# First attention: mask and maximum fused per head on VectorE, the subtraction of the maximum shared between GpSimd and ScalarE

## The chip, the cores and the metric

One core of a Trainium2 chip runs the whole program. The metric is the device time of one execution in microseconds, the median of several runs. Engines are named as in the profile: PE is TensorE (PEld its weight loads), DVE is VectorE, ACT is ScalarE, POOL is GpSimd, SP is SyncE.

## What is computed

Four layers follow each other on an activation of 8 sequences x 128 tokens x 256 features in float32: a grouped attention over a context, a non-local block, two long-head cross attentions with an MLP, and a self and a cross attention with an MLP. The change touches the first alone:

```python
q = hidden_state @ Wq + bq
k = encoder_hidden_state @ Wk + bk
v = encoder_hidden_state @ Wv + bv
q = q.reshape(b, l, KVH, GROUPS, HD).transpose(0, 2, 3, 1, 4)
...
scores = jnp.einsum('bkgld,bksd->bkgls', q, k) * scale
scores = scores + encoder_attention_mask[:, :, None, :, :]
attn = jax.nn.softmax(scores, axis=-1)
out = jnp.einsum('bkgls,bksd->bkgld', attn, v)
...
out = out @ Wo + bo
x = out + hidden_state
```

It has 32 query heads of 8 features in 8 key heads; each of 8 sequences has 128 queries and 128 keys. A normalisation over the features follows.

## The kernel before, in words

`short_head_attention` (line 748) runs the first attention as one block in which each engine has its own instruction stream, ordered by hand and tied to the others by semaphores. The only call stands at line 1937, with `multiply` False, so the mask is added and the branches for `multiply` don't run.

The work is cut into 64 groups g. A group is four heads of one sequence: a tile of 128 queries x (4 heads x 128 keys), 128 x 512 in float32, one PSUM bank. Four groups (j = 0 to 3) make a round r, two rounds a sequence, 16 rounds in all. The stages of a group:

- POOL `stage` (line 845): the keys of a sequence are repeated and masked into the head rows, two multiplications of 128 x 512 for each sequence, two sequences ahead.
- PE `scores(r)` (L904): four matmuls of 32 rows write the four banks of a round. It waits until DVE has masked all four groups of the round before (`masked_done`, 4 r), since the banks are the same.
- DVE `apply_mask(g)` (L1052): adds the mask while it copies a bank into the SBUF tile `masked`, of which there are eight (`NM`).
- DVE `maximum(g)` (L1058): the negated maximum of each of the four heads into `nmax`.
- POOL `subtract_max(g)` (L863): adds `nmax` to `masked` in place.
- ACT `exponents(g)` (L989): one exponential of the whole group into `probs`.
- PE `turn(g)` (L913): four transposes into a bank; ACT `evict_probs(g)` (L995) copies it into `probsT`; PE `values(g)` (L922): eight products with the values, which also give the sum of the exponentials.
- Once a round ACT `evict_results(r)` (L1000) copies the four groups' values, PE `turn_back(r)` (L931) transposes them, and DVE `normalise(r)` (L1065, L1070) divides by the sums. Once a sequence PE `turn_heads` (L939), ACT `evict_heads` (L1006), PE `out_product` (L947) and DVE `add_out` (L1083) follow.

PE and ACT go in steps s = 0 to 79. In step s PE issues, in this order, scores(s/4 + 1) if s is a multiple of 4, turn(s), values(s - 1), and, where they are due, turn_back, turn_heads and out_product; scores(0) comes ahead of step 0. In step s ACT issues exponents(s), then evict_results where due (s = 4 r + 5), evict_probs(s - 1) and evict_heads. An engine that waits holds up all that is behind it. DVE takes the masks and maxima of a round interleaved by hand, then normalise(r - 2) and add_out. POOL takes the four subtractions of a round and then, in round 1, `before.pool_bias` (L618: the output bias is added to all of x), after every second round `stage` for a later sequence, and in rounds 4 to 9 a part of `pool_split_first` (L1144, L1146: weights of the next layer are split in two).

The last attention, a function of its own with groups of the same shape, has its exponentials in another form (L2276): four instructions of 128 x 128 for each group, with the negated maximum as bias.

Of the kernel before, what the change touches and what calls it, by code (L numbers as in the profile page):

```python
# [17 lines left out]
ALU = mybir.AluOpType  # L18
ACT = mybir.ActivationFunctionType
X = mybir.AxisListType.X  # L20

P = 128
B = 8
S = 128
# [68 lines left out]
def load_weights(env, sp, a, weights, sem):  # L93
    for name, dst in weights.items():
# [23 lines left out]
FREE_VECTORS = ["L0_xattn_bo", "L0_xattn_gamma", "L0_xattn_beta", "L2_xattn_bo1", "L2_xattn_bo2",  # L118
                "L2_xattn_b_fc2", "L3_xattn_b_ao", "L3_xattn_b_co", "L3_xattn_b2"]
KV_HEADS, GROUP, HD0 = 8, 4, 8  # L120
HD3 = 16


# [621 lines left out]
            dve.tensor_scalar(self.env.bq_scaled[name][:, :], vector, float(HD3) ** -0.5, None, ALU.mult)  # L745


def short_head_attention(env, name, heads, hd, kv_heads, mask, per_sequence, multiply,
                         head_mask, q_all, k_all, v_all, w_o, v_bias, before, late=None,
                         ahead=None, norm_after=None, parts_ready=False, pool_after=None):  # L750

# [5 lines left out]
    TILES, ROWS = 4, 32  # L757
    NG = heads // 4
# [2 lines left out]
    GROUPS = B * NG  # L761
    SHARE = ROWS // hd
    W = 32
    NM = 5 if multiply else 8
    with ExitStack() as stack:
        sb = env.scoped(stack)
        masked = sb(name + "_masked", [P, NM, 4, S])
        probs = sb(name + "_probs", [P, 4, 4, S])
        group_mask = sb(name + "_group_mask", [P, SHARE])
        keys = sb(name + "_keys", [P, 2, KC, SHARE, S])  # L770
        shift = None if not multiply else sb(name + "_shift", [P, mask.shape[1], S])
        nmax = sb(name + "_nmax", [P, NM, 4])
        probsT = sb(name + "_probsT", [P, 4, 4 * S])
        results = sb(name + "_results", [P, 2, 4 * S])
# [4 lines left out]
        mask_made = env.sem(name + "_mask_made")  # L779
        staged = env.sem(name + "_staged")  # L780
        scores_up = [env.sem(f"{name}_scores_up{j}") for j in range(TILES)]
        masked_done = env.sem(name + "_masked")
        shifted = env.sem(name + "_shifted")
        max_done = env.sem(name + "_max")
        exp_done = env.sem(name + "_exp")
# [8 lines left out]
        heads_turned_out = env.sem(name + "_heads_turned_out")  # L794
        out_up = env.sem(name + "_out_up")
        added = env.sem(name + "_added")
        shift_done = env.sem(name + "_shift_done")
        late = LateParameters(env, late, YB) if late else None
        if ahead:
            ahead = Norm(env, sb, name + "_ahead", ahead[0], ahead[1], 1e-5, SB, like=before.norm, halves=(0,))  # L800
# [42 lines left out]
        @block.gpsimd  # L843
        def _(pool):
            def stage(b):
                for j in range(TILES):
                    wait(pool, scores_up[j], (b - 1) * RPS)
                for c in range(KC):
                    pool.tensor_tensor(keys[:, b % 2, c, :, :],
                                       k_all[:, c, b * S:(b + 1) * S].unsqueeze(1).to_broadcast([P, SHARE, S]),  # L850
                                       group_mask[:, :].unsqueeze(2).to_broadcast([P, SHARE, S]), ALU.mult)\
                        .then_inc(staged, 1)

            def add_shift(g):
                b = g // NG if per_sequence else 0
                pool.wait_ge(masked_done, g + 1)
                pool.tensor_tensor(masked[:, g % NM, :, :], masked[:, g % NM, :, :],
                                   shift[:, b, :].unsqueeze(1).to_broadcast([P, 4, S]), ALU.add)\
                    .then_inc(shifted, 1)

            def subtract_max(g):
                pool.wait_ge(max_done, g + 1)
                pool.tensor_tensor(masked[:, g % NM, :, :], masked[:, g % NM, :, :],  # L863
                                   nmax[:, g % NM, :].unsqueeze(2).to_broadcast([P, 4, S]), ALU.add)\
                    .then_inc(shifted, 1)

            if not parts_ready:
                before.pool_parts(pool)
            pool.wait_ge(mask_made, 1)
            pool.wait_ge(before.down, before.ready_half)  # L870
            stage(0)
            stage(1)
            if multiply:
                pool.wait_ge(shift_done, 1)
            pool.wait_ge(before.down, before.main)
            for r in range(ROUNDS):
                for j in range(TILES):
                    if multiply:
                        add_shift(4 * r + j)
                    else:  # L880
                        subtract_max(4 * r + j)
                if r == 1:
                    before.pool_bias(pool)
                if r % RPS == RPS - 1 and r // RPS + 2 < B:
                    stage(r // RPS + 2)
                if pool_after and 4 <= r < 4 + PairWeights.FIRST_PARTS:
                    pool_after(pool, r - 4)
                if norm_after and r == last_round(4) + 5:
                    norm_after.pool_rstd(pool)
            if ahead:  # L890
                ahead.pool_all(pool)

        @block.tensor
        def _(pe):
            def scores(r):
                b, c0 = divmod(r, RPS)
                pe.wait_ge(staged, KC * (b + 1))
                wait(pe, masked_done, 4 * r)
                chunks = [c0] if RPS > 1 else range(KC)
                n = SHARE * S  # L900
                for i, c in enumerate(chunks):
                    for j in range(TILES):
                        rows = slice(ROWS * j, ROWS * (j + 1))
                        mm = pe.matmul(SB[j][:, i * n:(i + 1) * n], q_all[rows, c, b * S:(b + 1) * S],  # L904
                                       keys[rows, b % 2, c, :, :], start=True, stop=True)
                        if i == len(chunks) - 1:
                            mm.then_inc(scores_up[j], 1)
# [69 lines left out]
        @block.scalar  # L977
        def _(act):
            def exponents(g):
                if multiply:  # L980
                    act.wait_ge(max_done, g + 1)
                    wait(act, turned, g - 3)
                    for h in range(4):
                        ins = act.activation(probs[:, g % 4, h, :], masked[:, g % NM, h, :], ACT.Exp,
                                             bias=nmax[:, g % NM, h:h + 1])
                else:
                    act.wait_ge(shifted, g + 1)
                    wait(act, turned, g - 3)
                    ins = act.activation(probs[:, g % 4, :, :], masked[:, g % NM, :, :], ACT.Exp)  # L989
                ins.then_inc(exp_done, 1)  # L990

            def evict_probs(g):
# [36 lines left out]
        def _(dve):  # L1029
# [9 lines left out]
            if late:  # L1039
                late.dve_copy(dve)  # L1040
            dve.wait_ge(env.mask_in, 16)
            if multiply:

                dve.tensor_scalar(shift[:, :, :], mask[:, :, :], 10000.0, -10000.0, ALU.mult, ALU.add)\
                    .then_inc(shift_done, 1)

            def apply_mask(g):
                r, j = divmod(g, TILES)
                b = g // NG if per_sequence else 0
                dve.wait_ge(scores_up[j], r + 1)  # L1050
                wait(dve, exp_done, g - NM + 1)
                dve.tensor_tensor(masked[:, g % NM, :, :], SB[j][:, :].rearrange("p (h n) -> p h n", n=S),  # L1052
                                  mask[:, b, :].unsqueeze(1).to_broadcast([P, 4, S]),
                                  ALU.mult if multiply else ALU.add).then_inc(masked_done, 1)

            def maximum(g):
                dve.wait_ge(shifted if multiply else masked_done, g + 1)
                dve.tensor_reduce(nmax[:, g % NM, :], masked[:, g % NM, :, :], X, ALU.max, negate=True)\  # L1058
                    .then_inc(max_done, 1)

            def normalise(r):
                b = r // RPS
# [22 lines left out]

            for r in range(ROUNDS + 4):
                if r < ROUNDS:
                    g = 4 * r
                    apply_mask(g)
                    apply_mask(g + 1)  # L1090
                    maximum(g)
                    apply_mask(g + 2)
                    maximum(g + 1)
                    apply_mask(g + 3)
                    maximum(g + 2)
                    maximum(g + 3)
                if 2 <= r < ROUNDS + 2:
                    normalise(r - 2)
                for b in range(B):
                    if last_round(b) + 4 == r:  # L1100
                        add_out(b)
                if r == last_round(4) + 4:
                    dve.wait_ge(added, B // 2)
                    if ahead:
                        ahead.dve_stats(dve, 0)
                    if norm_after:
                        norm_after.dve_stats(dve)
                if r == last_round(5) + 4:
                    if norm_after:
                        norm_after.dve_normalise(dve)  # L1110
                if r == last_round(6) + 4 and ahead:
                    ahead.dve_normalise(dve, 0)
# [768 lines left out]
def wait(engine, sem, value):  # L1881

    if not isinstance(value, int) or value > 0:
        engine.wait_ge(sem, value)  # L1884
# [11 lines left out]
def layer0(env, a):  # L1896

    with ExitStack() as stack:
# [20 lines left out]
        def repeat_keys(pool):  # L1919

            for c in range(KC):
# [12 lines left out]
                            pool_first=repeat_keys, ones=v_all[:, :, :, HD0:])  # L1934
        setup(env, a, before)
        parts.close()
        short_head_attention(env, "a0", 32, HD0, KV_HEADS, env.mask0, True, False,
                             env.head_mask8, q_all, k_all, v_all, env.w_o0, env.col("bv_of_heads"), before,
                             late=a, parts_ready=True,
                             pool_after=env.pair_weights.pool_split_first,  # L1940
# [531 lines left out]
```

## Time and profile before

| | |
|---|---|
| median of 3 runs | 1066.33 us (1066.33, 1066.33, 1069.94) |
| the profiled execution's own time | 1064.11 us |
| its span | 1062.4 us, mean granted TensorE clock 0.965 |
| busy time of the span | PE 956.8 us (90%), DVE 668.0 (63%), ACT 563.2 (53%), POOL 419.6 (39%) |
| groups of the first attention | the 64 subtractions (L863) start between 55.3 and 162.7 us |

The first attention takes some 11% of the span, so the shares over the whole span say little of it; it is read in its own stretch, from 53 to 172 us. Times in rows are microseconds from the span's start. In a row of instructions in order of time, "x2" says that two instructions are merged, with the time from the first start to the last end, and the bracket gives the engine's idle time before it and what ended that.

### The profile page before, as it was taken

The page shows a single profiled execution, that of the slowest core. Times are in us where ns is not written, and L with a number is a line of the kernel's source. Part 1 is how long each engine was busy: PE and PEld are TensorE (multiplying, and loading weights), DVE is VectorE, ACT ScalarE, POOL GpSimd, SP SyncE. Part 2 cuts the span into 40 slices and gives each one's busy share as a digit, 9 for nine tenths or more (in the row PEclk, how much of TensorE's full clock was granted, in tenths as well). Part 3 has the DMA queues.
Part 4 walks back from the last instruction along what each step waited for, and adds up shares of the span by engine and source line. Part 5 has one row for each costly group of instructions (what it writes and reads, how often), then busy time and mean ns, then how long its engine had stood idle before and what let it go on. Part 6 is the DMA issues. An engine that isn't in the chain of part 4 may idle for free. (4 is left out here: it accounts for less than half of the span.)

```text
span 1062.4 us, 21806 instructions
## 1 busy us (share of the span) xinstructions
PE 956.8 (90%) x7141; PEld 794.8 (75%) x7141; DVE 668.0 (63%) x1755; ACT 563.2 (53%) x1592; POOL 419.6 (39%) x477
## 2 busy tenths in 40 slices
PE   6968898799999999997999999999788788888789
PEld 5734556599998989975999999998578565665468
DVE  3277887556556665575565556557784677667492
ACT  2357775454455544532544554554341688888640
POOL 2188974502202222035022112200432897776360
PEclk9879999899999999998999999999899899999899
DMA  3420001101001110010011000000410000000001
GB/s 112 128 81 1 2 1 52 50 31 41 11 30 39 39 39 10 31 40 20 22 40 35 16 30 10 0 0 1 144 38 2 1 1 2 2 2 2 1 1 40
DMA packets 30579, 30.47 MB, mean 29 GB/s; under 512 B 2955, under 2 KB 29478, under 8 KB 30502
## 3 DMA queue, kind: packets, MB, share of 16 engines
q1 hardware_dynamic: 29158, 28.34, 8.7%
q10 hardware_dynamic: 1344, 1.15, 0.3%
q8 instruction: 44, 0.72, 0.3%
q14 instruction: 33, 0.27, 0.1%
HBM read 28.43 MB, written 1.05 MB: 28 GB/s over the span
## 5 line engine op out<-in xcount | busy, mean ns | idle before, releaser
L1530 ACT ACTIVATE la_probs<-bank,la_nmax 128x129 f32<-128x129 f32 x256 | 92.1, 365 | 227.0 <-DVE la_nmax L1610 227.0
L1618 DVE COPY la_probsT<-bank 128x256 f32<-128x256 f32 x128 | 53.8, 420 | 156.4 <-PE bank L1423 156.4
L1313 POOL CAST la_wo_hi<-la_wo_raw 128x512 fp32r<-128x512 f32 x16 | 11.0, 685 | 348.5 <-PE bank L89 348.3
L87 PE MATMUL bank<-la_wo_hi,la_o_lo 128*128 128x256 f32 x256 | 82.6, 323 | 1.2 <-DVE x L1641 1.2
L2276 ACT ACTIVATE at_probs<-at_masked,at_nmax 128x128 f32<-128x128 f32 x256 | 82.0, 407 | 2.7 <-DVE at_nmax L2355 2.7
L1626 DVE TENSOR_SCALAR la_probs_n<-la_probs,la_rinv 128x129 f32<-128x129 f32 x256 | 79.8, 355 | 4.5
L1436 PE MATMUL bank<-la_probsT,la_v 128*128 128x128 f32 x512 | 79.4, 278 | 2.9 <-DVE la_o_lo L1634 2.4
L1409 PE MATMUL bank<-la_kT,la_qT 128*128 128x130 f32 x512 | 78.9, 276 | 1.9 <-ACT la_qT L1514 1.0
L87 PE MATMUL bank<-la_w_hi,ctx_lo 128*128 128x256 f32 x256 | 72.4, 283 | 1.6 <-ACT la_v L1521 1.6
L863 POOL TENSOR_TENSOR a_masked<-a_masked,a_nmax 128x512 f32<-128x512 f32 x64 | 65.3, 1040 | 19.8 <-DVE a_nmax L1058 18.1
L89 PE MATMUL bank<-la_w_hi,ctx_hi 128*128 128x256 f32 x256 | 72.4, 283 | 0.0
L88 PE MATMUL bank<-la_w_lo,ctx_hi 128*128 128x256 f32 x256 | 72.3, 282 | 0.0
L1436 PEld LDWEIGHTS bank<-la_probsT,la_v 128*128 128x128 f32 x512 | 67.1, 191 | 6.9 <-issue 6.6
L1409 PEld LDWEIGHTS bank<-la_kT,la_qT 128*128 128x128 f32 x512 | 67.9, 190 | 5.7 <-issue 5.4
L89 PE MATMUL bank<-la_wo_hi,la_o_hi 128*128 128x256 f32 x256 | 71.8, 280 | 0.0
L88 PE MATMUL bank<-la_wo_lo,la_o_hi 128*128 128x256 f32 x256 | 71.7, 280 | 0.0
L87 PE MATMUL bank<-h_hi,la_w_lo 128*128 128x512 f32 x128 | 58.4, 456 | 8.7 <-DVE h_lo L452 7.0
L1547 ACT ACTIVATE la_o_hi<-bank 128x256 fp32r<-128x256 f32 x128 | 49.6, 388 | 26.1 <-PE bank L1436 25.8
L1610 DVE TENSOR_REDUCE la_nmax<-bank 128x2 f32<-128x258 f32 x128 | 53.4, 417 | 15.8 <-PE bank L1409 15.3
L1146 POOL TENSOR_TENSOR la_w_lo<-la_w_raw,la_w_hi 128x512 fp32r<-128x512 f32 x48 | 61.6, 1283 | 3.9
L1634 DVE TENSOR_TENSOR la_o_lo<-bank,la_o_hi 128x256 fp32r<-128x256 f32 x128 | 54.1, 423 | 5.1 <-ACT la_o_hi L1547 3.8
L87 PE MATMUL bank<-ctx_hi,la_w_lo 128*128 128x512 f32 x128 | 56.1, 438 | 0.9 <-ACT la_kT L1509 0.9
(300 smaller groups left out, 2949.4 us busy)
## 6 DMA issues: line engine op xcount, KB each, us to landing
la_w_raw<-in_L_xattn_wq SPq DMA_DIRECT2D x16, 256.0 KB, 2.9
la_w_raw<-in_L_xattn_wk SPq DMA_DIRECT2D x16, 256.0 KB, 3.2
la_w_raw<-in_L_xattn_wv SPq DMA_DIRECT2D x16, 256.0 KB, 3.6
la_wo_raw<-in_L_xattn_wo SPq DMA_DIRECT2D x16, 256.0 KB, 2.7
L_xattn_w_fc<-in_L_xattn_w_fc SPq DMA_DIRECT2D x2, 1024.0 KB, 10.0
L_xattn_w<-in_L_xattn_w SPq DMA_DIRECT2D x2, 1024.0 KB, 9.5
ctx_tok<-in_ctx ACTq DMA_DIRECT2D x1, 1024.0 KB, 8.2
x<-in_x SPq DMA_DIRECT2D x1, 1024.0 KB, 8.2
```

Source lines behind the costliest of these rows:

```text
L87: pe.matmul(out, ll, rh, start=start and k == 0, stop=False)
L88: pe.matmul(out, lh, rl, start=False, stop=False)
L89: mm = pe.matmul(out, lh, rh, start=False, stop=stop and k == n - 1)
L863: pool.tensor_tensor(masked[:, g % NM, :, :], masked[:, g % NM, :, :], nmax[:, g % NM, :].unsqueeze(2).to_broadcast([P, 4, S]), ALU.add)\
L1146: pool.tensor_tensor(self.lo[:, par, which], raw, f32_view(hi), ALU.subtract)\
L1409: mm = pe.matmul(SB[b % 2][:, h * T:(h + 1) * T], qT[:, par, h, b * S:(b + 1) * S], kT[:, par, h, b, :], start=True, stop=True)
L1436: mm = pe.matmul(OB[:, h * S:(h + 1) * S], v[:, own, (b - LP) % B, h * K:(h + 1) * K], probsT[:, (b - LP) % 2, h * S:(h + 1) * S], start=T ...
L1530: ins = act.activation(probs[:, b % 2, h, 0:S + 1], SB[b % 2][:, h * T:h * T + S + 1], ACT.Exp, bias=nmax[:, b % 2, h:h + 1], accum_out=de ...
L1618: dve.tensor_copy(probsT[:, (b - LT) % 2, :], TB[:, 0:2 * S]).then_inc(turned_out, 1)
L1626: ins = dve.tensor_scalar(probs_n[:, b % 2, h, :], probs[:, b % 2, h, 0:S + 1], rinv[:, b % 2, h:h + 1], None, ALU.mult)
L1634: dve.tensor_tensor(o_lo[:, b % 2, :], OB[:, 0:2 * S], f32_view(o_hi[:, b % 2, :]), ALU.subtract).then_inc(o_lo_done, 1)
L2276: ins = act.activation(probs[:, g % 4, h, :], masked[:, g % NM, h, :], ACT.Exp, bias=nmax[:, g % NM, h:h + 1])
```

## The change

In the first attention DVE masks and takes the maximum of one head in one instruction, `tensor_tensor_reduce`: it adds the mask to the scores, multiplies by -1, writes the product to `masked` and the smallest value (seeded with 3.0e38) to `nmax`. So `masked` holds the negated masked scores and `nmax` the negated maximum. There are four such instructions of 128 x 128 for a group, and one semaphore (`max_done`) in place of two; scores(r) now waits for it. For the groups j = 0 to 2 of a round POOL computes `nmax - masked` and ScalarE takes one exponential of 128 x 512. For j = 3 POOL does nothing, and ScalarE takes four exponentials of 128 x 128 with scale -1 and `nmax` as bias. DVE takes the groups of a round in order. The branches for `multiply`, which did not run, are gone.

```diff
+HUGE = 3.0e38
...
-    NM = 5 if multiply else 8
+    NM = 8
+    BY_POOL = TILES - 1
...
             def subtract_max(g):
                 pool.wait_ge(max_done, g + 1)
-                pool.tensor_tensor(masked[:, g % NM, :, :], masked[:, g % NM, :, :],
-                                   nmax[:, g % NM, :].unsqueeze(2).to_broadcast([P, 4, S]), ALU.add)\
-                    .then_inc(shifted, 1)
+                pool.tensor_tensor(masked[:, g % NM, :, :], nmax[:, g % NM, :].unsqueeze(2).to_broadcast([P, 4, S]),
+                                   masked[:, g % NM, :, :], ALU.subtract).then_inc(shifted, 1)
...
             for r in range(ROUNDS):
                 for j in range(TILES):
-                    if multiply:
-                        add_shift(4 * r + j)
-                    else:
+                    if j < BY_POOL:
                         subtract_max(4 * r + j)
...
             def scores(r):
                 b, c0 = divmod(r, RPS)
                 pe.wait_ge(staged, KC * (b + 1))
-                wait(pe, masked_done, 4 * r)
+                wait(pe, max_done, 4 * r)
...
             def exponents(g):
-                if multiply:
+                wait(act, turned, g - 3)
+                r, j = divmod(g, TILES)
+                if j < BY_POOL:
+                    act.wait_ge(shifted, BY_POOL * r + j + 1)
+                    ins = act.activation(probs[:, g % 4, :, :], masked[:, g % NM, :, :], ACT.Exp)
+                else:
                     act.wait_ge(max_done, g + 1)
-                    wait(act, turned, g - 3)
                     for h in range(4):
                         ins = act.activation(probs[:, g % 4, h, :], masked[:, g % NM, h, :], ACT.Exp,
-                                             bias=nmax[:, g % NM, h:h + 1])
-                else:
-                    act.wait_ge(shifted, g + 1)
-                    wait(act, turned, g - 3)
-                    ins = act.activation(probs[:, g % 4, :, :], masked[:, g % NM, :, :], ACT.Exp)
+                                             bias=nmax[:, g % NM, h:h + 1], scale=-1.0)
                 ins.then_inc(exp_done, 1)
...
-            def apply_mask(g):
+            def mask_and_max(g):
+
                 r, j = divmod(g, TILES)
                 b = g // NG if per_sequence else 0
                 dve.wait_ge(scores_up[j], r + 1)
                 wait(dve, exp_done, g - NM + 1)
-                dve.tensor_tensor(masked[:, g % NM, :, :], SB[j][:, :].rearrange("p (h n) -> p h n", n=S),
-                                  mask[:, b, :].unsqueeze(1).to_broadcast([P, 4, S]),
-                                  ALU.mult if multiply else ALU.add).then_inc(masked_done, 1)
-
-            def maximum(g):
-                dve.wait_ge(shifted if multiply else masked_done, g + 1)
-                dve.tensor_reduce(nmax[:, g % NM, :], masked[:, g % NM, :, :], X, ALU.max, negate=True)\
-                    .then_inc(max_done, 1)
+                for h in range(4):
+                    ins = dve.tensor_tensor_reduce(masked[:, g % NM, h, :], SB[j][:, h * S:(h + 1) * S], mask[:, b, :],
+                                                   -1.0, HUGE, ALU.add, ALU.min, nmax[:, g % NM, h:h + 1])
+                ins.then_inc(max_done, 1)
...
             for r in range(ROUNDS + 4):
                 if r < ROUNDS:
-                    g = 4 * r
-                    apply_mask(g)
-                    apply_mask(g + 1)
-                    maximum(g)
-                    apply_mask(g + 2)
-                    maximum(g + 1)
-                    apply_mask(g + 3)
-                    maximum(g + 2)
-                    maximum(g + 3)
+                    for j in range(TILES):
+                        mask_and_max(4 * r + j)
```

## Rows read from the trace of the kernel before

**Rows 1.** busy us from 100 to 120: PE, PEld, DVE, ACT, POOL; granted clock:

```profile
100.00:120.00 20.00, 17.86 (x189) 10.05 (x188) 16.17 (x32) 15.35 (x32) 19.76 (x22) 1.00 0.01 2
```

**Rows 2.** waits from 53 to 172 us (total us, times, longest us):

```profile
ACT a_results L1000 <- PE bank L922: 21.6, 14, 2.3
...
ACT a_probs L989 <- POOL a_masked L863: 10.9, 5, 5.6
```

**Rows 3.** one round in time: start us, us; ScalarE, then TensorE:

```profile
110.81 0.60 ACT L1000 ACTIVATE a_results<-bank 128x512 f32<-128x512 f32 x1 [2.35 <-PE bank L922]
...
117.31 0.60 ACT L1000 ACTIVATE a_results<-bank 128x512 f32<-128x512 f32 x1 [0.90 <-PE bank L922]
...
119.28 0.64 ACT L989 ACTIVATE a_probs<-a_masked 128x512 f32<-128x512 f32 x1
...
119.80 0.61 ACT L995 ACTIVATE a_probsT<-bank 128x512 f32<-128x512 f32 x1
...
124.50 0.60 ACT L1000 ACTIVATE a_results<-bank 128x512 f32<-128x512 f32 x1 [2.35 <-PE bank L922]
...
119.91 0.66 PE L931 MATMUL bank<-ident,a_results 128*128 128x128 f32 x4
...
120.29 0.47 PEld L913 LDWEIGHTS bank<-ident,a_probs 128*128 128x128 f32 x4
...
120.93 0.16 PEld L922 LDWEIGHTS bank<-a_probsT,v_all 128*32 128x32 f32 x8 [0.17 <-issue]
```

**Rows 4.** instructions in order of time: VectorE's round and the scores behind it:

```profile
109.82 1.29 DVE L1052 TENSOR_TENSOR a_masked<-bank,mask 128x512 f32<-128x512 f32 x2 [0.63 <-PE bank L904]
...
113.41 1.27 DVE L1058 TENSOR_REDUCE a_nmax<-a_masked 128x4 f32<-128x512 f32 x2
...
115.16 1.14 PE L904 MATMUL bank<-a_keys,q_all 32*128 32x512 f32 x8
...
116.32 1.29 DVE L1052 TENSOR_TENSOR a_masked<-bank,mask 128x512 f32<-128x512 f32 x2 [1.16 <-PE bank L904]
```

**Rows 5.** groups by line and form, 53 to 172 us (busy us, mean ns; idle before):

```profile
L1052 DVE TENSOR_TENSOR a_masked<-bank,mask 128x512 f32<-128x512 f32 x64 | 42.4, 683 | 14.5 <-PE bank L904 14.4
...
L1070 DVE TENSOR_TENSOR a_heads_out<-bank,a_rinv 128x128 f32<-128x128 f32 x16 | 4.7, 292 | 0.5
...
L863 POOL TENSOR_TENSOR a_masked<-a_masked,a_nmax 128x512 f32<-128x512 f32 x64 | 65.3, 1040 | 19.8 <-DVE a_nmax L1058 18.1
```

**Rows 6.** instructions in order of time: ScalarE's accumulator read in the second attention:

```profile
303.03 0.19 ACT L1530 ACTIVATION_READ_ACCUMULATOR la_probs<-bank,la_nmax 128x1 f32 x1
...
303.12 0.36 ACT L1530 ACTIVATE la_probs<-bank,la_nmax 128x129 f32<-128x129 f32 x1
```

**Rows 7.** instructions in order of time: ScalarE in the last attention:

```profile
881.94 1.30 ACT L2276 ACTIVATE at_probs<-at_masked,at_nmax 128x128 f32<-128x128 f32 x4
...
883.10 0.62 ACT L2283 ACTIVATE at_probsT<-bank 128x512 f32<-128x512 f32 x1
```

**Rows 8.** instructions in order of time: the start of the stage and its stall:

```profile
53.29 1.29 DVE L1052 TENSOR_TENSOR a_masked<-bank,mask 128x512 f32<-128x512 f32 x2 [1.31 <-PE bank L904]
...
57.10 2.09 PE L904 MATMUL bank<-a_keys,q_all 32*128 32x512 f32 x8 [3.88 <-DVE a_masked L1052]
...
65.52 4.54 POOL L618 TENSOR_TENSOR x<-x,free_L_xattn_bo 128x2048 f32<-128x2048 f32 x1
...
73.09 0.63 ACT L989 ACTIVATE a_probs<-a_masked 128x512 f32<-128x512 f32 x1 [4.39 <-POOL a_masked L863]
...
73.77 0.66 PE L913 MATMUL bank<-ident,a_probs 128*128 128x128 f32 x4 [3.05 <-ACT a_probs L989]
...
74.85 0.60 ACT L1000 ACTIVATE a_results<-bank 128x512 f32<-128x512 f32 x1
...
83.44 0.60 ACT L1000 ACTIVATE a_results<-bank 128x512 f32<-128x512 f32 x1 [2.11 <-PE bank L922]
```

**Rows 9.** the same view as rows 1, 77 to 80 us:

```profile
77.00:80.00 3.00, 3.00 (x20) 2.06 (x18) 0.55 (x2) 1.58 (x3) 3.00 (x4) 0.50 0.01 3
```

More of the change, by code:

```diff
@@ L745, in dve_copy, with short_head_attention @@
             dve.tensor_scalar(self.env.bq_scaled[name][:, :], vector, float(HD3) ** -0.5, None, ALU.mult)
-def short_head_attention(env, name, heads, hd, kv_heads, mask, per_sequence, multiply,
+def short_head_attention(env, name, heads, hd, kv_heads, mask, per_sequence,
                          head_mask, q_all, k_all, v_all, w_o, v_bias, before, late=None,
@@ L770, in short_head_attention @@
         keys = sb(name + "_keys", [P, 2, KC, SHARE, S])
-        shift = None if not multiply else sb(name + "_shift", [P, mask.shape[1], S])
         nmax = sb(name + "_nmax", [P, NM, 4])
@@ L781, in short_head_attention @@
         scores_up = [env.sem(f"{name}_scores_up{j}") for j in range(TILES)]
-        masked_done = env.sem(name + "_masked")
         shifted = env.sem(name + "_shifted")
@@ L796, in short_head_attention @@
         added = env.sem(name + "_added")
-        shift_done = env.sem(name + "_shift_done")
         late = LateParameters(env, late, YB) if late else None
@@ L852, in stage @@
                         .then_inc(staged, 1)
-            def add_shift(g):
-                b = g // NG if per_sequence else 0
-                pool.wait_ge(masked_done, g + 1)
-                pool.tensor_tensor(masked[:, g % NM, :, :], masked[:, g % NM, :, :],
-                                   shift[:, b, :].unsqueeze(1).to_broadcast([P, 4, S]), ALU.add)\
-                    .then_inc(shifted, 1)
             def subtract_max(g):
                 pool.wait_ge(max_done, g + 1)
-                pool.tensor_tensor(masked[:, g % NM, :, :], masked[:, g % NM, :, :],
-                                   nmax[:, g % NM, :].unsqueeze(2).to_broadcast([P, 4, S]), ALU.add)\
-                    .then_inc(shifted, 1)
+                pool.tensor_tensor(masked[:, g % NM, :, :], nmax[:, g % NM, :].unsqueeze(2).to_broadcast([P, 4, S]),
+                                   masked[:, g % NM, :, :], ALU.subtract).then_inc(shifted, 1)
             if not parts_ready:
@@ L872, in _ @@
             stage(1)
-            if multiply:
-                pool.wait_ge(shift_done, 1)
             pool.wait_ge(before.down, before.main)
@@ L979, in exponents @@
             def exponents(g):
-                if multiply:
+                wait(act, turned, g - 3)
[4 more added lines that the diff above has]
+                else:
                     act.wait_ge(max_done, g + 1)
-                    wait(act, turned, g - 3)
                     for h in range(4):
                         ins = act.activation(probs[:, g % 4, h, :], masked[:, g % NM, h, :], ACT.Exp,
-                                             bias=nmax[:, g % NM, h:h + 1])
-                else:
-                    act.wait_ge(shifted, g + 1)
-                    wait(act, turned, g - 3)
-                    ins = act.activation(probs[:, g % 4, :, :], masked[:, g % NM, :, :], ACT.Exp)
+                                             bias=nmax[:, g % NM, h:h + 1], scale=-1.0)
                 ins.then_inc(exp_done, 1)
@@ L1041, in _ @@
             dve.wait_ge(env.mask_in, 16)
-            if multiply:
-                dve.tensor_scalar(shift[:, :, :], mask[:, :, :], 10000.0, -10000.0, ALU.mult, ALU.add)\
-                    .then_inc(shift_done, 1)
-            def apply_mask(g):
+            def mask_and_max(g):
                 r, j = divmod(g, TILES)
@@ L1936, in layer0 @@
         parts.close()
-        short_head_attention(env, "a0", 32, HD0, KV_HEADS, env.mask0, True, False,
+        short_head_attention(env, "a0", 32, HD0, KV_HEADS, env.mask0, True,
                              env.head_mask8, q_all, k_all, v_all, env.w_o0, env.col("bv_of_heads"), before,
```

## The prediction

> **What bounds the kernel now.** I began with busy time in a 20 us stretch of the first attention [rows 1]: POOL is busy 19.76 of 20 us, PE 17.86, DVE 16.17, ACT 15.35. By that view POOL looks like the limit, and the change takes a quarter of POOL's subtractions away. The waits say otherwise [rows 2]: ScalarE waits for POOL's subtraction 10.9 us in 5 places, of which 5.6 us is the very first group and 4.39 us one stall in the third round [rows 8]. That leaves 0.9 us for all the rest. What recurs is ScalarE waiting for TensorE's value products at the copy of the results, 21.6 us in 14 waits.
>
> So I followed one round in order of time [rows 3]. ScalarE copies the previous round's results at 110.81, 117.31 and 124.50: rounds last 6.50 and 7.19 us in turn, the longer one holding the output product. From the copy at 117.31 on ScalarE works without a gap; the exponential of the round's fourth group (j = 3) runs from 119.28 to 119.92. TensorE turns results back until 120.57, overlaps that with the load of the fourth group's probabilities from 120.29 on, and runs without a long wait up to the last value product, which releases the copy at 124.50. The loop is thus ScalarE for about 3 us and then TensorE for about 4. DVE and POOL work beside it, a round ahead.
>
> **DVE part.** Per group DVE now runs a masking pass of 683 ns [rows 5] and a maximum of much the same length. A pair of masking passes takes 1.29 us [rows 4], so the second starts 0.61 us after the first. Against the 292 ns of a 128-column pass from PSUM [rows 5] a column costs (683 - 292)/384 = 1.02 ns, which leaves 0.09 us of fixed cost from start to start. A round's eight passes run from 109.82 to 114.68, 1.21 us a group [rows 4].
>
> Four fused passes of 128 columns replace each pair. The trace has no fused pass; call a group's four T. Their main part is 4 x (0.13 + 0.09) = 0.88, and if the maximum came free, that is the lower end. Upper end: each pass finishes before its maximum is read, and the read before the next pass, 4 x (0.292 + 0.19) = 1.93, with the 0.19 us of ScalarE's accumulator read [rows 6]. Nearest row: that same read lets the next exponential start 0.09 us after its own start, so it adds about 0.09, and T = 4 x (0.13 + 0.09 + 0.09) = 1.24, which I take. DVE then does the same work in the same time as before: the saved pass is eaten by fixed costs.
>
> The Trainium skill (VectorE: DVE Perf Modes, section "Two Vector instructions with no wait between them") says that an instruction which also writes out its accumulator is two, the pass and a read; ScalarE's rows show just that for ScalarE, and no DVE row here does. By that page's cycle table (section on the TRN2 errata) I estimate 4 x (258 + 61) ns = 1.28 us, and the sum below would be 0.3 us higher.
>
> What waits for T: the next round's scores now wait for four maxima in place of four masks. Scores start at 115.16 and DVE at 116.32 [rows 4], 1.16 us later; with 0.1 us back to PE, a short round carries T up to (6.50 - 1.26)/4 = 1.31, a long one up to 1.48, and with the 0.3 us that each round gains below up to 1.38 and 1.56. At 1.24 DVE stays hidden.
>
> **ScalarE part.** The fourth group's one exponential becomes four of 128 columns with a bias. The last attention has this form [rows 7]: four take 1.30 us from first start to last end, and the next instruction starts 1.16 us after the first. Against 0.64 and 0.52 now [rows 3], the fourth group is ready 0.66 us later, at 119.28 + 1.30 = 120.58. TensorE's load stands 0.05 us behind an exponential that it waits for (73.72 and 73.77 [rows 8]), so it moves from 120.29 to 120.63, and the value product behind the turn from 120.93 by much the same (a turn that overlaps nothing takes 0.66 us there): **0.3 us on the loop in every round**. The value product's own input, the third group's copy, starts at 119.28 + 1.16 and ends by 121.1, in time. The other half of the 0.66 us lies beside the turn back. Lower end: 0, if ScalarE came to the group earlier; upper end: 0.66. Scale -1 in place of 1 costs nothing: it is a constant of the same instruction.
>
> Rounds before the stall don't pay, since the stall absorbs it, nor does the one at the low clock, where TensorE is late anyway. Of the 14 intervals between copies from 74.85 on, 13 pay: 13 x 0.3 = **+3.9 us**.
>
> **POOL part.** Three subtractions of 1.04 us [rows 5] in place of four; the operands are swapped and plus becomes minus, on the same tile, so I keep the time. POOL is off the loop, so 16 us of its work vanish for nothing, except at the stall [rows 8]. In round 1 POOL subtracts, then adds a bias to x (65.52, 4.54 us), then stages keys, then subtracts for round 2; ScalarE waits 4.39 us for that until 73.09 and TensorE 3.05 us until 73.77. The bias now starts when round 1's third subtraction ends. The chain: DVE starts at 53.29; scores(1) start 4T + 0.14 later and take 2.09 us (now 57.10, released by the fourth mask); three groups on DVE, 3T; POOL 1.04. That is 56.56 + 7T: at T = 1.24 it gives 65.24 against 65.52, **-0.3 us** at the stall's end. The first exponential comes earlier, but TensorE takes it up only behind scores(1), 1.3 us later than now; the stall absorbs that too. At T = 0.88 the bias starts 2.8 us earlier and nearly all of TensorE's 3.05 us are gone; at T = 1.93 it starts 4.5 us later.
>
> **Clock.** The granted clock is 0.50 from 77 to 80 us [rows 9], that is 1.2 and not 2.4 GHz, after TensorE idled 3.05 us at the stall; the interval from 74.85 to 83.44 [rows 8] lasts 8.59 us, 2.1 more than a short round. With T = 1.24 the idle time is 0.3 us shorter at its end and up to 1.3 at its start, so 1.5 to 2.7 us, and I assume that the clock still falls.
>
> Sum: 3.9 - 0.3 = **+3.6 us**. The profiled execution (1064.11 us, span 1062.4) becomes 1067.7; the median of the runs is 1066.33, 2.2 higher, and on that I forecast 1069.9. That is +0.3%; a measurement of this kernel can tell about 0.5%, 5.3 us, from no change.
>
> **Rivals.**
> 1. *DVE becomes the bound.* Place: the next round's scores behind the fourth maximum. It decides from T = 1.38 (short rounds) and 1.56 (long). At T = 1.6 a short round lasts 1.26 + 6.4 = 7.66, 1.2 more than now, a long one 0.5 more: 14 rounds at 0.8 give 11.4, the start (56.56 + 11.2 - 65.52) 2.2: about 1080. At 1.93 rounds last 8.98, 2.1 above the mean of 6.85: 30 us, and the start 4.5: about 1101. For it: four instructions, perhaps eight, in place of two. Against: the second masking pass starts before the first ends [rows 4, 5]. The Trainium skill (VectorE: DVE Perf Modes, section "The DRAIN you can't avoid") says that the next operation does not start until the pipe is empty, and its rules for kernel authors advise few operations rather than fused ones; the pair of masking passes here, 1.29 us for two of 683 ns, does not agree, and no run here shows it for a fused pass. Chance 0.26.
> 2. *The stall shrinks enough for the clock to hold.* That saves 2.1 us, but the round so recovered pays its 0.3: 1069.9 - 1.8 = 1068.1; at T = 0.88, 1066.3 + 4.2 - 2.8 - 2.1 = 1065.6. For it: 1.5 to 2.7 us of idling are less than 3.05. Against: most of it remains. Chance 0.16.
> 3. *ScalarE's four exponentials are hidden*: 1066.3 - 0.3 = 1066.0, or with the stall and the low clock gone 1066.3 - 2.8 - 2.1 = 1061.4. Against it stands the gapless chain of rows 3. Chance 0.07.
>
> A first fused pass that had to load something for 1 us or so would lose itself in the same stall.
>
> **How the numbers follow.** The forecast has the remaining 0.51; with T at 1.38 it reaches 1066.3 + 0.7 + 3.9 = 1070.9, just below the bound. Faster by over 0.5% needs all of rival 3 and more: 0.05. Slower by over 0.5% is rival 1 and the edge of the forecast: 0.29. The rest is 0.66. The range runs from 1064.5, below rival 2 at its best, to 1080, rival 1 at T = 1.6; the likeliest case alone spans 1066 to 1072.
>
> **What would show it.** Copies of results about 6.8 and 7.5 us apart; the fourth group's exponentials 1.3 us long with TensorE's turn right behind them; fused groups about 1.2 us apart; the bias pass near 65 us. It is wrong if scores wait for the maxima in every round (rival 1), if rounds keep 6.50 and 7.19 us (rival 3), or if no low clock follows the stall (rival 2).

## The result, and the profile after

The changed kernel takes 1060.97 us (median of 20 runs) against 1066.89 us (20 runs): a ratio of 0.9954, 95% interval 0.9936 to 0.9972. That is 0.5% faster, and below the range of 1064.5 to 1080. The same kernel run again gave 1060.48 against 1067.87 us, 0.9934 (0.9912 to 0.9956), so the gain repeats. Runs of one kernel differ by far more than the interval: 1060.5 to 1069.9 before, 1059.2 to 1068.6 after. The run profiled first (1065.89 us, span 1064.2) is one of the slower, so the two traces can't be compared by their spans. They are compared by the **stage**, from the start of VectorE's first pass to the start of the last copy of results: 116.03 us before, 114.77 after, and 114.88 in the profile of the repeated run.

Groups by line and form in the changed kernel, 53 to 172 us (busy us, mean ns; idle before), answering to [rows 5, 7]:

```profile
L1037 DVE CUSTOM_DVE_ANT_0 a_masked<-bank,mask 128x128 f32<-128x128 f32 x248 | 53.6, 286 | 21.4 <-PE bank L891 21.4
L1037 DVE DVE_READ_ACCUMULATOR2_ANT a_nmax<- 128x1 f32 x248 | 20.5, 83 | 0.0
...
L975 ACT ACTIVATE a_probs<-a_masked,a_nmax 128x128 f32<-128x128 f32 x64 | 20.4, 405 | 0.0
...
L855 POOL TENSOR_TENSOR a_masked<-a_nmax,a_masked 128x512 f32<-128x512 f32 x48 | 48.6, 1043 | 31.8 <-DVE a_nmax L1037 31.8
```

VectorE's fused pass lasts 286 ns, the accumulator's read 83 ns, both rows of their own; POOL's subtraction is as long as its addition was (1043 and 1040 ns). In order of time (start us, us):

```profile
51.46 0.08 DVE L1037 DVE_READ_ACCUMULATOR2_ANT a_nmax<- 128x1 f32 x1
51.46 0.28 DVE L1037 CUSTOM_DVE_ANT_0 a_masked<-bank,mask 128x128 f32<-128x128 f32 x1
51.67 0.08 DVE L1037 DVE_READ_ACCUMULATOR2_ANT a_nmax<- 128x1 f32 x1
51.67 0.28 DVE L1037 CUSTOM_DVE_ANT_0 a_masked<-bank,mask 128x128 f32<-128x128 f32 x1
```

Each pass starts 0.21 us after the one before, at the very time at which that one's accumulator read is recorded. A group, four such steps, takes about T = 0.85 us. That is just under the 0.88 us estimated for passes without any read, so no delay by the read is left to see.

A later round, ScalarE first, then TensorE (answering to [rows 3]):

```profile
97.48 0.60 ACT L987 ACTIVATE a_results<-bank 128x512 f32<-128x512 f32 x1 [0.90 <-PE bank L909]
...
99.45 1.28 ACT L975 ACTIVATE a_probs<-a_masked,a_nmax 128x128 f32<-128x128 f32 x4
...
104.93 0.60 ACT L987 ACTIVATE a_results<-bank 128x512 f32<-128x512 f32 x1 [2.20 <-PE bank L909]
...
111.69 0.60 ACT L987 ACTIVATE a_results<-bank 128x512 f32<-128x512 f32 x1 [0.90 <-PE bank L909]
...
100.78 0.43 PEld L900 LDWEIGHTS bank<-ident,a_probs 128*128 128x128 f32 x4 [0.28 <-ACT a_probs L975]
...
101.36 0.16 PEld L909 LDWEIGHTS bank<-a_probsT,v_all 128*32 128x32 f32 x8 [0.16 <-ACT a_probsT L982]
```

The fourth group's four exponentials (99.45) end at 100.73, TensorE loads them at 100.78, and the value product follows at 101.36. The copies stand 7.45 and 6.76 us apart, against 7.19 and 6.50: 0.26 us more in each.

The start of the stage and the place of the stall (answering to [rows 8, 9]); the last line is busy time by stretch, whose figure behind POOL's count is the granted clock:

```profile
54.64 2.09 PE L891 MATMUL bank<-a_keys,q_all 32*128 32x512 f32 x8 [3.73 <-DVE a_nmax L1037]
...
57.73 3.04 POOL L855 TENSOR_TENSOR a_masked<-a_nmax,a_masked 128x512 f32<-128x512 f32 x3 [2.59 <-DVE a_nmax L1037]
...
60.73 4.54 POOL L619 TENSOR_TENSOR x<-x,free_L_xattn_bo 128x2048 f32<-128x2048 f32 x1
...
67.97 1.14 PE L891 MATMUL bank<-a_keys,q_all 32*128 32x512 f32 x8
...
68.36 0.63 ACT L971 ACTIVATE a_probs<-a_masked 128x512 f32<-128x512 f32 x1 [0.90 <-POOL a_masked L855]
...
69.04 0.66 PE L900 MATMUL bank<-ident,a_probs 128*128 128x128 f32 x4
...
70.12 0.60 ACT L987 ACTIVATE a_results<-bank 128x512 f32<-128x512 f32 x1
...
76.51 0.60 ACT L987 ACTIVATE a_results<-bank 128x512 f32<-128x512 f32 x1 [1.14 <-PE bank L909]
```

```profile
77.00:80.00 3.00, 2.24 (x27) 1.34 (x27) 2.18 (x21) 3.00 (x9) 3.00 (x4) 1.00 0.02 5
```

Scores of the second round start 3.61 us after VectorE's first pass (3.81 before), the bias pass 9.70 after it (12.23 before). ScalarE waits for POOL 0.90 us in the third round, not 4.39, TensorE does not idle for it (the turn at 69.04 follows the scores of 67.97), and the granted clock is 1.00 from 77 to 80 us. The two intervals of copies around the stall last 6.39 and 6.39 us, against 9.24 and 8.59.

### The profile page after: what moved, and what is told of

Its sections match the earlier page's. It is cut to its first block and busy times, and to the rows that moved or that the text cites. A ratio compares the mean times of both kernels' runs of the same rounds, so it can differ in the third digit from the quotient of the medians.

```text
span 1064.2 us, 22222 instructions
## 1 busy us (share of the span) xinstructions
PE 960.7 (90%) x7141; PEld 796.3 (75%) x7141; DVE 646.9 (61%) x2139; ACT 571.3 (54%) x1640; POOL 402.9 (38%) x461
## 5 line engine op out<-in xcount | busy, mean ns | idle before, releaser
L1037 DVE CUSTOM_DVE_ANT_0 a_masked<-bank,mask 128x128 f32<-128x128 f32 x256 | 55.3, 286 | 22.3 <-PE bank L891 22.3
L855 POOL TENSOR_TENSOR a_masked<-a_nmax,a_masked 128x512 f32<-128x512 f32 x48 | 48.6, 1043 | 31.8 <-DVE a_nmax L1037 31.8
```

The lines of the kernel that those rows point to most:

```text
L1037: ins = dve.tensor_tensor_reduce(masked[:, g % NM, h, :], SB[j][:, h * S:(h + 1) * S], mask[:, b, :], -1.0, HUGE, ALU.add, ALU.min, nmax[: ...
```

## The experiments

The loop-and-stall theory is the prediction's: the stage is set by ScalarE and TensorE in turn, plus the stall behind POOL's bias pass and the clock that falls after it. The first rival is that the lighter load on POOL and VectorE pays by itself. Behind them stands a question that the prediction did not ask: the stage explains 1.2 to 1.3 us of the 5.9, so where are the others?

| kernel | stage, us | bias pass after first VectorE pass, us | median, us | ratio to before (95%) | mean clock of the runs |
|---|---|---|---|---|---|
| before | 116.03 | 12.23 | 1065.7 to 1067.9 | | 0.960 to 0.961 |
| changed | 114.77 | 9.70 | 1060.97 | 0.9954 (0.9936 to 0.9972) | 0.968 |
| changed, again | 114.88 | 9.69 | 1060.48 | 0.9934 (0.9912 to 0.9956) | 0.969 |
| four on POOL | 112.06 | 10.70 | 1061.9 | 0.9973 (0.9956 to 0.9990) | 0.964 |
| ScalarE's group alone | 116.29 | 11.23 | 1064.35 | 0.9995 (0.9977 to 1.0013) | 0.967 |
| bias pass cut | 112.23 | four parts | 1062.29 | 0.9981 (0.9965 to 0.9997) | 0.964 |
| ScalarE's group at j = 1 | 113.04 | 10.39 | 1062.35 | 0.9978 (0.9960 to 0.9996) | 0.964 |
| stall put back | 118.94 | 12.88 | 1068.87 | 1.0017 (0.9994 to 1.0039) | 0.962 |
| four on POOL, bias cut | 111.08 | four parts | 1056.61 | 0.9909 (0.9879 to 0.9938) | 0.968 |
| j = 1, bias cut | 110.14 | four parts | 1055.87 | 0.9879 (0.9862 to 0.9897) | 0.970 |
| changed, 0.77 us later | 114.71 | 9.64 | 1062.4 | 0.9970 (0.9949 to 0.9991) | 0.967 |
| changed, 1.47 us later | 114.68 | 9.63 | 1067.84 | 0.9995 (0.9972 to 1.0018) | 0.963 |
| before, 0.78 us later | 116.10 | 12.16 | 1069.29 | 1.0019 (0.9996 to 1.0042) | 0.959 |
| before, 1.46 us later | 116.01 | 12.16 | 1064.92 | 0.9979 (0.9958 to 1.0000) | 0.965 |

Stage and bias come from each kernel's one profile, the medians from its timed runs (20 of the changed kernel, 5 or 6 of its repetition and of the two combinations, 12 of the others); the ratio is to runs of the kernel before on the same chip in the same sitting. The clock is that of the whole program, the stage included.

**Four subtractions on POOL again.**

```diff
-    BY_POOL = TILES - 1
+    BY_POOL = TILES
```

> The changed kernel with all four subtractions of a round on GpSimd again (VectorE's fused passes stay). Loop-and-stall theory: copies of results go back to 6.50 and 7.19 us apart, the bias pass starts 10.7 us after VectorE's first pass (12.2 before, 9.7 changed), TensorE idles about 1.5 us at the stall, and the stage takes 112.4 us from VectorE's first pass to the last copy of results if the clock holds at the stall, 114.5 if it falls (before 116.0, changed 114.8); about 1063 us. Rival (GpSimd's lighter load is what pays): back to 1066.9 us.

Copies of results, in order of time:

```profile
83.70 0.60 ACT L987 ACTIVATE a_results<-bank 128x512 f32<-128x512 f32 x1 [0.90 <-PE bank L909]
...
90.90 0.60 ACT L987 ACTIVATE a_results<-bank 128x512 f32<-128x512 f32 x1 [2.34 <-PE bank L909]
...
97.39 0.60 ACT L987 ACTIVATE a_results<-bank 128x512 f32<-128x512 f32 x1 [0.90 <-PE bank L909]
```

7.20 and 6.49 us: the 0.26 us a round came with ScalarE's group. The stage is 112.06 us where 112.4 was expected with the clock held, and it held although TensorE idled 1.29 us at the stall. So POOL's lighter load is not what pays; with the load back, the stage is 2.7 us shorter than in the changed kernel. From the kernel before, this one differs by VectorE's fused passes alone: they are worth 4.0 us of stage, with the bias pass 1.53 us earlier, as long as there is a stall to shorten. The median is near the 1063 us expected, but it does not follow the stage: 1061.9 us is no better than the changed kernel.

**ScalarE's group alone, VectorE as before.** `subtract_max` runs for j = 0 to 2, and `exponents` takes this branch for j = 3:

```diff
+                else:
+                    act.wait_ge(max_done, g + 1)
+                    wait(act, turned, g - 3)
+                    for h in range(4):
+                        ins = act.activation(probs[:, g % 4, h, :], masked[:, g % NM, h, :], ACT.Exp,
+                                             bias=nmax[:, g % NM, h:h + 1])
```

> The kernel before with one part of the change alone: the fourth group of a round goes to ScalarE as four exponentials with a bias, VectorE keeps its mask pass and its maximum. Loop-and-stall theory: copies of results 6.76 and 7.45 us apart, the bias pass one subtraction (1.0 us) earlier, the clock falls at the stall as before: +3.4 - 1.0, 1069 us; 1067 if the clock holds. Rival (GpSimd's lighter load is what pays): 1063 us or less.

TensorE's first turn behind the stall:

```profile
70.52 0.66 PE L914 MATMUL bank<-ident,a_probs 128*128 128x128 f32 x4 [0.97 <-ACT a_probs L990]
```

Rounds of 6.76 and 7.45 us, the bias pass 1.00 us earlier: both as expected. But the clock, which was expected to fall, held: ScalarE waits 1.94 us at the stall in place of 4.39, and TensorE idles 0.97 in place of 3.05. So the stage is 116.29, and this half of the change costs what it gives. The median, 1064.35 us, is the same as before by its interval; for a held clock 1067 was expected.

**The bias pass cut into four**, in the kernel before:

```diff
-                if r == 1:
-                    before.pool_bias(pool)
+                if 1 <= r <= 4:
+                    before.pool_bias(pool, r - 1)
...
+        pool.tensor_tensor(env.x[:, two, :], env.x[:, two, :],
...
-                if b == 0:
-                    dve.wait_ge(before.bias_added, 1)
+                dve.wait_ge(before.bias_added, b // 2 + 1)
```

> The kernel before with GpSimd's one bias pass of 4.54 us over x cut into four passes of two sequences each, after the subtractions of rounds 1 to 4; nothing else changes. Loop-and-stall theory: no stall of ScalarE in the third round, TensorE doesn't idle there, no stretch at 0.50 at 75 to 82 us, rounds stay at 6.50 and 7.19: 3.05 + 2.1 less, 1061.7 us. Rival (VectorE's and GpSimd's work set the time): 1066.9 us, no change.

The stall and the low clock are gone and the stage is 3.8 us shorter, with not one pass on VectorE changed. Of the 5.15 us expected, 1.4 did not come: some of the next intervals grew, one from 6.49 to 7.82 us, since POOL is now late with the first subtraction of a round (ScalarE's waits for it, in order of time; the last stands in the interval of 7.82):

```profile
67.22 0.63 ACT L990 ACTIVATE a_probs<-a_masked 128x512 f32<-128x512 f32 x1 [1.17 <-POOL a_masked L864]
...
79.65 0.63 ACT L990 ACTIVATE a_probs<-a_masked 128x512 f32<-128x512 f32 x1 [1.35 <-POOL a_masked L864]
...
86.78 0.63 ACT L990 ACTIVATE a_probs<-a_masked 128x512 f32<-128x512 f32 x1 [1.72 <-POOL a_masked L864]
...
94.67 0.63 ACT L990 ACTIVATE a_probs<-a_masked 128x512 f32<-128x512 f32 x1 [2.42 <-POOL a_masked L864]
```

**ScalarE's group at j = 1 in place of j = 3.**

```diff
-    BY_POOL = TILES - 1
+    BY_ACT = 1
...
-                    if j < BY_POOL:
+                    if j != BY_ACT:
                         subtract_max(4 * r + j)
...
-                if j < BY_POOL:
-                    act.wait_ge(shifted, BY_POOL * r + j + 1)
+                if j != BY_ACT:
+                    act.wait_ge(shifted, 3 * r + (j if j < BY_ACT else j - 1) + 1)
```

> The changed kernel with ScalarE's own group moved from the fourth (j = 3) to the second (j = 1) of a round; GpSimd subtracts for j = 0, 2, 3. Loop-and-stall theory: ScalarE waits 0.9 to 2.2 us for the copy of results right behind that group, so the 0.66 us lie in idle time: copies 6.50 and 7.19 us apart, the bias pass 0.7 us later than in the changed kernel, about 1058 us. Rival (ScalarE's total time counts, wherever the group stands): 6.76 and 7.45 us apart, 1061 to 1062 us.

```profile
98.37 1.27 ACT L975 ACTIVATE a_probs<-a_masked,a_nmax 128x128 f32<-128x128 f32 x4
99.89 0.60 ACT L987 ACTIVATE a_results<-bank 128x512 f32<-128x512 f32 x1 [0.26 <-PE bank L909]
```

The same four exponentials (98.37, 1.27 us) now stand ahead of the copy at 99.89, for which ScalarE still waits 0.26 us (0.90 in the changed kernel). Rounds are back at 6.49 and 7.19: the cost lay in the place of the group, not in ScalarE's total time. The stage gained less than the 3.4 us of that, 1.7, as POOL subtracts for the fourth group at the end of round 1: bias pass 0.7 us later, ScalarE waits 2.88 us there, and the clock fell for a stretch (0.50 from 73 to 76 us). The median, 1062.35 us, is near the rival's figure and not the 1058 expected; it is the rounds that decide against the rival.

**The changed kernel again, and the stall put back.** The first is unedited; in the second two memsets that nothing reads stand ahead of the bias pass:

```diff
+        spare = sb(name + "_spare", [P, 1792])
+        spared = env.sem(name + "_spared")
...
                 if r == 1:
+                    pool.memset(spare[:, :], 0.0).then_inc(spared, 1)
+                    pool.wait_ge(spared, 1)
+                    pool.memset(spare[:, :], 0.0)
                     before.pool_bias(pool)
```

> The changed kernel, nothing edited. The stage (VectorE's first pass to the last copy of results) is 114.8 us within 0.6 again, 1.3 less than before. If the rest of the 5.9 us is the change's own doing, the median is 1061 again, with a mean granted clock of 0.971. If it is the clock in later layers, which no instruction of the change touches, the median may lie anywhere from 1059 to 1066 and goes with the mean clock of the runs, at an unchanged stage.

> The changed kernel with two memsets of 1792 columns (1.76 us each) on GpSimd ahead of its bias pass; nothing reads them. Loop-and-stall theory: the stall of the kernel before comes back, the bias pass starts 13.2 us after VectorE's first pass, ScalarE waits some 4.4 us there and TensorE some 3 us, the clock falls to 0.50 behind it: the stage takes 114.8 + 3.2 + 2 = 120 us, 1066 us in all. Rival (the stall is hidden anyway and the gain comes from VectorE's shorter passes): stage 114.8 us, 1061 us.

ScalarE's wait and the long intervals are back (POOL, then ScalarE, in order of time, then TensorE's first turn behind the stall):

```profile
61.94 1.59 POOL L872 MEMSET a_spare<- 128x1792 f32 x1
...
65.15 4.54 POOL L619 TENSOR_TENSOR x<-x,free_L_xattn_bo 128x2048 f32<-128x2048 f32 x1
...
72.77 0.63 ACT L976 ACTIVATE a_probs<-a_masked 128x512 f32<-128x512 f32 x1 [3.96 <-POOL a_masked L857]
...
74.53 0.60 ACT L992 ACTIVATE a_results<-bank 128x512 f32<-128x512 f32 x1
...
81.91 0.60 ACT L992 ACTIVATE a_results<-bank 128x512 f32<-128x512 f32 x1 [1.28 <-PE bank L914]
...
73.45 0.66 PE L905 MATMUL bank<-ident,a_probs 128*128 128x128 f32 x4 [3.00 <-ACT a_probs L976]
```

TensorE idles 3.00 us there, and the clock falls again (0.57 from 75 to 79 us). 3.2 us of POOL work that nothing needs cost 4.2 us of stage, where 5.2 were expected. The stall is on the path. The median rose by 8 us; what is above the 4.2 lies outside the stage.

**Both remedies together**: four on POOL with the cut bias, and j = 1 with the cut bias.

> The changed kernel with all four subtractions on GpSimd and its bias pass cut into four after rounds 1 to 4. Loop-and-stall theory: no ScalarE term and no stall, every round 6.50 or 7.19 us, clock held: stage 116.0 - 3.05 - 2.1 = 110.9 us. Rival (GpSimd has no room for four subtractions and a part of the bias in rounds 2 to 5, as the cut bias pass alone has shown with rounds of 6.76 and 7.83): stage 112 us.

> The changed kernel with ScalarE's own group at j = 1 and the bias pass cut into four after rounds 1 to 4: GpSimd has 1 us more room in a round than with four subtractions. Loop-and-stall theory: no stall, every round 6.50 or 7.19 us: stage 110.9 us, the shortest of all. Rival (GpSimd's late subtraction of the fourth group holds ScalarE up): rounds above 7.19, stage 112 us or more.

Up to the last two, all rounds last 6.13, 6.50 or 7.19 us in both. With the fused passes POOL fits a part of the bias into a round; with VectorE as before it was late. From round 2 on POOL works without a gap in "four on POOL" with the cut bias as in the cut bias alone, but it reaches that round 13.9 us after VectorE's first pass in place of 15.5; that this start is what saves it is inferred. The second, 1055.87 us, is the shortest measured, 1.2% under the kernel before and 5 us under the changed one:

```profile
70.83 0.60 ACT L988 ACTIVATE a_results<-bank 128x512 f32<-128x512 f32 x1 [0.64 <-PE bank L910]
...
76.96 0.60 ACT L988 ACTIVATE a_results<-bank 128x512 f32<-128x512 f32 x1 [0.64 <-PE bank L910]
...
83.46 0.60 ACT L988 ACTIVATE a_results<-bank 128x512 f32<-128x512 f32 x1 [0.26 <-PE bank L910]
...
90.64 0.60 ACT L988 ACTIVATE a_results<-bank 128x512 f32<-128x512 f32 x1 [1.70 <-PE bank L910]
```

**Only later.** One memset that nothing reads, ahead of VectorE's first pass, puts off the whole stage and all behind it, in the changed kernel and in the one before:

```diff
+        spare = sb(name + "_spare", [P, 1792])
...
                 dve.wait_ge(scores_up[j], r + 1)
+                if g == 0:
+                    dve.memset(spare[:, 0:960], 0.0)
```

> The changed kernel with one memset of 960 columns (about 1.0 us, read by nothing) on VectorE ahead of its very first fused pass: the whole stage starts 1 us later and is otherwise the same. If the later layers run at a better clock because of something that the change does, the median is 1060.7 + 1.0 = 1061.7 us. If it hangs on when the later layers begin, the median moves by something other than 1.0, and the mean granted clock with it (0.971 now, 0.960 to 0.966 otherwise).

> The same with 1792 columns, about 1.9 us. Something that the change does: 1062.6 us. When the later layers begin: another step, up or down, than the 1.9 us put in, with the mean clock.

> The kernel before with the 960-column memset ahead of its first masking pass. Something that the change does: 1067 + 1.0 = 1068 us. When the later layers begin: a step other than 1.0, possibly down, with a higher mean clock.

> The kernel before with the 1792-column memset. Something that the change does: 1069 us. When the later layers begin: a step other than 1.9, possibly down, with a higher mean clock.

The memsets put the stage off by 0.77 and 1.47 us. The changed kernel then took 1.4 and 6.9 us more than its 20 runs of an earlier sitting (by the ratios to the kernel before, 1.7 and 4.4), the kernel before 2.4 more and 2.0 us less than its median in that sitting. The clearest case is the last: the delay alone would make its ratio 1.0014, outside its interval of 0.9958 to 1.0000. All four stages kept their length within 0.2 us. No instruction of the later layers differs, and the time does not go with the delay, but in all four with the mean clock of the runs (0.967, 0.963; 0.959, 0.965). One kernel's runs among themselves show the same: of the changed kernel's 20, the 14 with a mean clock of 0.966 or more took 1059.2 to 1062.0 us, the six with 0.964 or less 1064.0 to 1068.6. The two profiles of the changed kernel show where: busy time in two stretches of the later layers and in all that follows the last copy of results, first profile, then the repeated one.

```profile
740.00:790.00 50.00, 40.16 (x164) 31.42 (x163) 39.91 (x83) 18.33 (x35) 22.06 (x26) 0.80 0.29 97
...
960.00:1058.00 98.00, 83.46 (x615) 65.37 (x613) 60.21 (x114) 51.98 (x131) 42.01 (x45) 0.93 0.03 9
...
165.80:1064.20 898.40, 822.05 (x5902) 708.01 (x5902) 561.00 (x1538) 465.46 (x1399) 315.54 (x362) 0.96 0.08 24
```

```profile
740.00:790.00 50.00, 40.01 (x194) 32.12 (x194) 42.05 (x86) 19.40 (x36) 21.75 (x26) 0.90 0.29 97
...
960.00:1058.00 98.00, 81.58 (x586) 64.40 (x586) 56.49 (x104) 47.68 (x119) 38.96 (x41) 0.95 0.04 12
...
165.90:1058.10 892.20, 815.48 (x5902) 702.24 (x5902) 561.12 (x1538) 465.83 (x1399) 315.58 (x362) 0.98 0.08 24
```

The granted clock from 740 to 790 us is 0.80 in the one and 0.90 in the other, 0.93 and 0.95 at the end; from the last copy of results to the end the first takes 898.4 us at 0.96 and the second 892.2 at 0.98, with the same instructions. So some 6 us hang on how much of the later layers runs at 1.2 GHz. What decides that stays open. Counted from the span's start, it is not the time at which they are reached: both profiles reach them at the same time, 165.8 and 165.9 us. Nor are the delays put in large beside what comes by itself: in the 14 profiles VectorE's first pass, or the memset ahead of it, starts between 50.7 and 53.3 us, though no kernel changes anything before that. So the delayed kernels show that a shift which changes no work behind it can move the total by something other than its length, and not that a given moment is a good or a bad one.

## Why the prediction was wrong

- *What bounds the stage*: right, away from the stall. POOL's 19.76 of 20 us did not matter, and rounds became longer by ScalarE's group, 0.26 us where 0.3 was forecast, with 1.28 and 1.16 us for the four exponentials as in the last attention. The loop's term, +3.9, measured 13 x 0.26 = +3.4.
- *T*: **the step that failed first.** I took 1.24 us from the nearest row, ScalarE's accumulator read, behind whose start the next exponential starts after 0.09 us. On VectorE the read is an instruction of its own as well, and adds nothing that shows: T is 0.85, just under the lower end. The Trainium skill (VectorE: DVE Perf Modes, section "Two Vector instructions with no wait between them") says that an instruction which also writes out its accumulator is two, and the trace agrees: 248 passes and 248 reads from 53 to 172 us. My estimate of 1.28 us from its cycle table is not borne out: I added up pass and read, but passes start 0.21 us apart. Nor is the sentence that rival 1 leaned on, that the next operation does not start until the pipe is empty: a pass of 0.286 us is followed after 0.21. The same section of the Trainium skill (VectorE: DVE Perf Modes, "The DRAIN you can't avoid") goes on that an operation that is not held starts earlier, and such an earlier start is what this trace shows.
- *The stall*: its chain, 56.56 + 7T, had T wrong above all. With 0.85 it gives 62.5, on the old time base; measured, 53.29 + 9.70 = 63.0. The other 0.5 us are a link of the chain: with T below POOL's 1.04 us a subtraction, POOL's three subtractions run back to back (57.73, 3.04 us) and no longer wait for VectorE's third group. The stall lost not 0.3 us but all of TensorE's idle time.
- *The clock*: I assumed that it falls all the same; with no idle time left at the stall it held. The 8.59 us interval became 6.39, 2.2 less where I had priced 2.1. This is rival 2 near its best, for which the text had 1065.6 us, 0.7 less than before. The stage measured 1.3 less: -2.9 and -2.2 in the two intervals, +3.4 on the loop, and +0.4 ahead of the first copy, where nothing was priced.
- *DVE as the bound* (rival 1, 0.26) and *ScalarE hidden* (rival 3): wrong, as rounds of 6.76 and 7.45 us show.
- *The range*: **the step that put the time below it.** The range came from the stage alone, and all else was taken as unchanged, without a reason. The stage's own -1.3 us would have given 1066.9 - 1.3 = 1065.6, inside the range. The other 4.7 us lie outside the stage. The two profiles show that the clock in the later layers can move the total by as much; that it makes up all of the 4.7 us is inferred, and why the mean clock rose stays open. An estimate from [rows 8, 9]: the low stretch behind the stall, now gone, counts for 0.003 of the rise from 0.960 or 0.961 to 0.968 (8.59 us at a granted clock of 0.60, of a span of 1062.4). The gain of 5.9 us came again in the repeated runs, so it is real for this program as it stands, but only 1.2 to 1.3 us of it were found in the work that was changed.

## What to carry to other kernels

Where two engines hand a loop to and fro, ask at which point of the loop a longer instruction stands: the same four exponentials cost 0.26 us a round at j = 3 and nothing at j = 1, in front of a wait. A stall that left TensorE idle for 3 us was worth 5 here, as the clock fell behind it; look for the work that makes it before making other engines faster. And when a change of a stage moves the total by more than the stage, compare the stage in two profiles, repeat the run, and delay the rest by a useless instruction before crediting the change.

## What the runs showed of the hardware that I had not expected

- On VectorE the accumulator read (83 ns) and the next pass are recorded from the same time on: fused passes of 128 columns start 0.21 us apart. On ScalarE the next instruction starts 0.09 us behind the start of the read [rows 6].
- TensorE's granted clock in the later layers differs between executions of one kernel: 0.96 and 0.98 behind the stage, and 6.2 us in time, though both reached them at the same time of the span. With a useless memset ahead of the stage the kernel before was 2.0 us faster (1.46 us of delay).
- After TensorE's 3.05 us of idling its clock fell to 0.50 [rows 8, 9], and so it did after 3.00 us with the stall put back and, for a stretch, after 1.54 and 0.64 us at j = 1; after 0.97 us ("ScalarE's group alone") and 1.29 us ("Four subtractions on POOL again") it held.
